# Packed attention operands: term rows spread over every eighth partition, spare rows set to zero, wrapped spans in rising order

## The diff under test

A packing transfer now carries a term of both halves: from all 128 partitions of the parts into the sixteen rows m, m + 8, m + 16, ... Element e of term m stands in row 8 e + m of its half, so rows 6 and 7 of every eight are spare. Matmuls contract over all 64 rows of a half; the spare rows are filled with zeros, or with ones in the places that the shift rows meet, by sixteen transfers of 128 KB from a new input of constants, in place of six of 24 KB. A pack is 6 transfers in place of 12. Where a span of queries or keys wraps, its two pieces are taken in rising order of position, so that one strided access takes both as the moving operand; masks, edge constants, blending weights and the values' order follow it.

```diff
@@ pack @@
                     if part == s:
-                        for par in range(2):
-                            r = 64 * par + HD * m
-                            eng.dma_start(dst[r:r + HD, :, :], parts[64 * par:64 * par + 64, s, :]).then_inc(loaded, 16)
+                        eng.dma_start(dst[m:P:8, :, :], parts[:, s, :]).then_inc(loaded, 16)
@@ spans @@
-        def halves(m, w):
+        def span64(row, m, w):
+
             lo = 64 * m + 32 * w
-            return ((0, lo, 64),) if lo + 64 <= T else ((0, lo, 32), (32, 0, 32))
+            if lo + 64 <= T:
+                return row[:, lo:lo + 64]
+            return row.rearrange("p (a k) -> p a k", k=32)[:, 0:T // 32:T // 32 - 1, :]
+
+        def parts64(m, w):
+
+            lo = 64 * m + 32 * w
+            return ((0, lo, 64),) if lo + 64 <= T else ((0, 0, 32), (32, lo, 32))
+
+        def span128(row, u):
+
+            if u > 0:
+                return row[:, 64 * u - 64:64 * u + 64]
+            return row.rearrange("p (a k) -> p a k", k=64)[:, 0:NU:NU - 1, :]
@@ scores0 @@
-                            r = slice(64 * par, 64 * par + SPLIT)
+                            r = slice(64 * par, 64 * par + 64)
                             o = bank[par][64 * blk:64 * blk + 64, j * P:(j + 1) * P]
                             w_, k = Q0[b][r, 4 * hf + j, q0:q0 + 64], K0[b]
-                            if q0 == 0:
-                                te.matmul(o[:, 0:64], w_, k[r, 4 * hf + j, T - 64:T], start=False, stop=True, skip_group_check=True)
-                                ins = te.matmul(o[:, 64:128], w_, k[r, 4 * hf + j, 0:64], start=False, stop=True, skip_group_check=True)
-                            else:
-                                ins = te.matmul(o, w_, k[r, 4 * hf + j, q0 - 64:q0 + 64], start=False, stop=True, skip_group_check=True)
+                            ins = te.matmul(o, w_, span128(k[r, 4 * hf + j, :], q0 // 64), start=False, stop=True, skip_group_check=True)
@@ scores1 (logits1 likewise, with q and k exchanged) @@
-                            r = slice(64 * par, 64 * par + SPLIT)
-                            for q_to, q_at, q_n in halves(m, w):
-                                for k_to, k_at, k_n in halves(m, w):
-                                    o = bank[par][64 * w + q_to:64 * w + q_to + q_n, 64 * pr + k_to:64 * pr + k_to + k_n]
-                                    ins = te.matmul(o, q[r, pr, q_at:q_at + q_n], k[r, pr, k_at:k_at + k_n],
-                                                    start=not masked, stop=True, skip_group_check=True)
+                            r = slice(64 * par, 64 * par + 64)
+                            for to, lo, n in parts64(m, w):
+                                ins = te.matmul(bank[par][64 * w + to:64 * w + to + n, 64 * pr:64 * pr + 64], q[r, pr, lo:lo + n],
+                                                span64(k[r, pr, :], m, w), start=not masked, stop=True, skip_group_check=True)
@@ sync_program @@
+            def spare_rows(n, *buffers):
+                for rows, ones_first in buffers:
+                    sp.dma_start(rows[6:P:8, :, :], a["spare"][ones_first].bitcast(BF16)).then_inc(spare_in[n], 16)
+                    sp.dma_start(rows[7:P:8, :, :], a["spare"][0].bitcast(BF16)).then_inc(spare_in[n], 16)
...
                     for s in range(3):
-                        r = 64 * par + SPLIT + s
+                        r = 64 * par + 8 * s + 6
                         sp.dma_start(q2pk[r:r + 1, :, :], sh3[64 + 32 * par:96 + 32 * par, s, :]).then_inc(f.q2ld, 16)
...
             load_blob("masks")
-            for kp in K0[0:3]:
-                for par in range(2):
-                    sp.dma_start(kp[64 * par + SPLIT:64 * par + SPLIT + 3, :, :], a["ones3"].bitcast(BF16)).then_inc(ones_in, 16)
+            spare_rows(0, (K0[0], 1), (Q0[0], 0))
             load_blob("third")
             load_blob("edges")
             pack0(0, 0)
+            spare_rows(1, (K0[1], 1), (Q0[1], 0))
+            spare_rows(2, (K0[2], 1), (q2pk, 0))
...
                     if s == at(5, 0):
+                        sp.wait_ge(f.sum, NU * B)
+                        sp.wait_ge(f.vp, B)
+                        spare_rows(3, (K1[1], 0), (Q1[2], 0))
                         sp.wait_ge(f.spread, B)
```

More of the change, by code:

```diff
@@ L27 @@
 ROT = 16
-SPLIT = 6 * HD
 BIG = 1e10
@@ L266, in block_kernel @@
         spread_in = sem("spread_in")
-        ones_in = sem("ones_in")
+        spare_in = [sem(f"spare_rows_in{n}") for n in range(4)]
         made = sem("constants_made")
@@ L485, in q_packed0 @@
         def q_packed0(b):
-            return f.qld, 192 * (b + 1)
+            return f.qld, 96 * (b + 1)
         def k_packed0(b):
-            return (f.kld0, 192) if b == 0 else (f.kld, 192 * b)
-        def halves(m, w):
+            return (f.kld0, 96) if b == 0 else (f.kld, 96 * b)
+        def span64(row, m, w):
             lo = 64 * m + 32 * w
-            return ((0, lo, 64),) if lo + 64 <= T else ((0, lo, 32), (32, 0, 32))
+            if lo + 64 <= T:
[8 more added lines that the diff above has]
+            return row.rearrange("p (a k) -> p a k", k=64)[:, 0:NU:NU - 1, :]
         def tensor_program(te):
@@ L544, in values0 @@
                 misc.take(te, f.v, b + 1)
-                te.matmul(M[0:64, 0:32], xnT[:, b * T + T - 64:b * T + T], W["L0_wv"], start=True, stop=True)
-                te.matmul(M[64:128, 0:32], xnT[:, b * T:b * T + 64], W["L0_wv"], start=True, stop=True)
+                te.matmul(M[0:64, 0:32], xnT[:, b * T:b * T + 64], W["L0_wv"], start=True, stop=True)
+                te.matmul(M[64:128, 0:32], xnT[:, b * T + T - 64:b * T + T], W["L0_wv"], start=True, stop=True)
                 for u in range(1, NU):
@@ L575, in scores0 @@
                 if n == 0:
-                    te.wait_ge(f.qld, 192 * (b + 1))
+                    te.wait_ge(f.qld, 96 * (b + 1))
                     te.wait_ge(*k_packed0(b))
+                    if b < 2:
+                        te.wait_ge(spare_in[b], 64)
                     if b == 0:
@@ L621, in logits0 @@
                 if u == 0:
-                    te.wait_ge(f.q2ld, 288 * (b + 1))
+                    te.wait_ge(f.q2ld, 192 * (b + 1))
                     if b == 0:
-                        te.wait_ge(ones_in, 96)
+                        te.wait_ge(spare_in[2], 64)
                 slots[place].take(te, f.p, NU * b + u + 1)
@@ L632, in logits0 @@
                     for par in range(2):
-                        r = slice(64 * par, 64 * par + SPLIT + 3)
+                        r = slice(64 * par, 64 * par + 64)
                         o = bank[par][:, pr * 64:pr * 64 + 64]
@@ L636, in logits0 @@
                         if u == 0:
-                            te.matmul(o[0:64, :], k[r, pr, T - 64:T], q, start=False, stop=True, skip_group_check=True)
-                            ins = te.matmul(o[64:128, :], k[r, pr, 0:64], q, start=False, stop=True, skip_group_check=True)
+                            te.matmul(o[0:64, :], k[r, pr, 0:64], q, start=False, stop=True, skip_group_check=True)
+                            ins = te.matmul(o[64:128, :], k[r, pr, T - 64:T], q, start=False, stop=True, skip_group_check=True)
                         else:
@@ L698, in values1 @@
                     else:
-                        te.matmul(o[64:96, :], xrT[:, lo + 32:lo + 64], W["L1_wv"], start=True, stop=True)
-                        ins = te.matmul(o[96:128, :], xrT[:, b * T:b * T + 32], W["L1_wv"], start=True, stop=True)
+                        te.matmul(o[64:96, :], xrT[:, b * T:b * T + 32], W["L1_wv"], start=True, stop=True)
+                        ins = te.matmul(o[96:128, :], xrT[:, lo + 32:lo + 64], W["L1_wv"], start=True, stop=True)
                 ins.then_inc(g1.vp, 1)
@@ L705, in scores1 @@
                 if m == 0:
-                    te.wait_ge(g1.qld, 192 * (b + 1))
-                    te.wait_ge(g1.kld, 192 * (b + 1))
+                    te.wait_ge(g1.qld, 96 * (b + 1))
+                    te.wait_ge(g1.kld, 96 * (b + 1))
                     if b == 0:
                         te.wait_ge(in_["edges"], 16)
+                    if b == 1:
+                        te.wait_ge(spare_in[3], 64)
                 slots[place].take(te, g1.mx, NU * b + m + 1)
@@ L748, in logits1 @@
                         for par in range(2):
[L749 to L754, removed]
+                            r = slice(64 * par, 64 * par + 64)
+                            for to, lo, n in parts64(m, w):
+                                ins = te.matmul(bank[par][64 * w + to:64 * w + to + n, 64 * pr:64 * pr + 64], k[r, pr, lo:lo + n],
+                                                span64(q[r, pr, :], m, w), start=False, stop=True, skip_group_check=True)
                 ins.then_inc(g1.sc2, 1)
@@ L1049, in normalise_x @@
                     if c == 2:
-                        dv.wait_ge(f.q2ld, 288 * B)
+                        dv.wait_ge(f.q2ld, 192 * B)
```

(26 more changed lines are left out.)

## The computation

```python
xn = _layernorm(x)
# layer 0: rms-normed q, k; causal window of 64; fitness-weighted scores
attn = einsum('bhtd,bhsd->bhts', q, k) / sqrt(8)
gene_means = mean(sigmoid(attn * mask), -1)
denom = gene_means + 0.5
gene_fitness = 1 / (denom * sum(1 / denom, axis=2, keepdims=True))
attn_w = softmax(attn * mask * gene_fitness[..., None] + (1 - mask) * -1e10)
s = (attn_w @ v_full) @ w_o + b_o
x = x + s * silu(2 * expert_of(xn))          # one expert per token, gelu
xn = _layernorm(x)
# layer 1: layernorm, q, k, v; windows of 64 tokens that start every 32 tokens,
# the overlap of two windows blended with linspace(0, 1); projection, residual, gelu MLP
for i in range(0, S, 32):
    start, end = max(0, i - 16), min(S, i + 48)
    wo = softmax(q[start:end] * 8**-0.5 @ k[start:end].T) @ v[start:end]
x = x + s * silu(expert_of(xn))              # one expert per token, relu
```

## The kernel as it stood

| | before |
|---|---|
| median of 3 runs | 638.12 us |
| profiled execution: time, span | 638.9 us, 637.1 us |
| TensorE matmul busy | 448.0 us (70%), x6638 |
| VectorE busy | 381.1 us (60%) |
| ScalarE busy | 209.9 us (33%) |
| GpSimd busy | 128.9 us (20%) |
| q1, the hardware queue: packets, moved | 40184, 32.15 MB |
| mean granted TensorE clock | 0.737 of full |

### One profiled run, no edit

How to read it: one execution, slowest core, us unless ns; L and a number is a source line. 1 busy time by engine, 2 the same in 40 slices (tenths; PEclk the granted TensorE clock), 3 DMA queues, 4 the chain that set the end, 5 groups by cost and what they waited for, 6 DMA issues and landing times.

```text
span 637.1 us, 15748 instructions
## 1 busy us (share of the span) xinstructions
PE 448.0 (70%) x6638; PEld 320.0 (50%) x6638; DVE 381.1 (60%) x910; ACT 209.9 (33%) x247; POOL 128.9 (20%) x156
## 2 busy tenths in 40 slices
PE   3645854867787854594777858546999888888736
PEld 1632644655575622252544346324778665775524
DVE  5641893349775684679874677327554753454337
ACT  2301440347735731352151232002631126106312
POOL 5257000100010020040504110630100120001361
PEclk9656595779898765575675766555978888779858
DMA  8684038544865035404344151136433633140012
GB/s 237 165 135 164 10 81 168 162 134 133 171 163 160 11 51 69 54 18 75 70 89 56 31 68 20 41 58 222 128 93 107 179 116 104 63 141 21 26 43 66
DMA packets 48749, 62.13 MB, mean 98 GB/s; under 512 B 9380, under 2 KB 40484, under 8 KB 48660
## 3 DMA queue, kind: packets, MB, share of 16 engines
q1 hardware_dynamic: 40184, 32.15, 24.4%
q0 software_dynamic: 8496, 28.99, 16.3%
HBM read 37.13 MB, written 8.06 MB: 71 GB/s over the span
## 4 chain that ended last, share of the span: by engine, by line
PE 38%; DVE 18%; another core or an unknown queue 13%; issue 10%; ACT 7%; SPq 6%; DMA 6%; POOL 2%; DVEq 0%; ACTq 0%
PE ps_turn L393 8%; SPq L303 5%; PE ps_turn L381 4%; DMA xg<-sorted_x 3%; DVE tsum L1179 3%; DVE gm L1176 3%; PE ps_score L753 3%; PE ps_proj L799 3%; PE ps_score L788 2%; PE ps_proj L770 2%; PE ps_score L725 2%; PE ps_proj L655 2%; ACT pT L931 1%; PE ps_proj L664 1%
## 5 line engine op out<-in xcount | busy, mean ns | idle before, releaser
L931 ACT ACTIVATE pT<-ps_score 128x1024 f32<-128x1024 f32 x64 | 65.3, 1023 | 174.6 <-PE ps_score L753 76.3
L1176 DVE TENSOR_REDUCE gm<-ps_score 128x8 f32<-128x1024 f32 x32 | 39.0, 1220 | 48.0 <-ACT pT L922 30.1
L358 POOL DMA_DIRECT2D wblock<-in_L_we x38 | 20.5, 539 | 232.4 <-issue 232.4
L393 PE MATMUL ps_turn<-wblock,xn 128*128 128x128 f32 x368 | 59.0, 327 | 10.3 <-ACT xn L407 9.6
L922 ACT ACTIVATE pT<-ps_score 128x1024 f32<-128x1024 f32 x32 | 32.7, 1023 | 101.8 <-PE ps_score L599 61.1
L393 PEld LDWEIGHTS ps_turn<-wblock,xn 128*128 128x128 f32 x368 | 56.0, 240 | 12.4 <-ACT xn L407 11.3
L381 PE MATMUL ps_turn<-xgT,wblock 128*128 128x128 f32 x368 | 52.0, 299 | 8.6 <-issue 7.1
L381 PEld LDWEIGHTS ps_turn<-xgT,wblock 128*128 128x128 f32 x368 | 48.9, 213 | 11.2 <-issue 9.4
L1280 DVE TENSOR_REDUCE gm<-ps_score 128x16 f32<-128x1024 f32 x32 | 39.0, 1218 | 20.9 <-PE ps_score L725 19.6
L428 DVE TENSOR_TENSOR ys<-ps_turn,wblock 128x256 f32<-128x256 f32 (+1 forms) x24 | 9.9, 411 | 55.7 <-PE ps_turn L393 55.5
L1470 POOL DMA_INDIRECT moe<-sorted_y,pos x32 | 30.8, 961 | 56.2 <-DMA sorted_y<-ys 29.5
(11 more groups left out here) (284 smaller groups left out, 908.0 us busy)
## 6 DMA issues: line engine op xcount, KB each, us to landing
wblock<-in_L_we POOLq DMA_DIRECT2D x38, 578.0 KB, 5.4
wblock<-in_L_we SPq DMA_DIRECT2D x8, 578.0 KB
qT<-xs SPq DMA_DIRECT2D x48, 64.0 KB
q2raw<-xn SPq DMA_DIRECT2D x48, 64.0 KB
xg<-sorted_x SPq DMA_DIRECT2D x22, 128.0 KB, 2.5
sorted_y<-ys SPq DMA_DIRECT2D x22, 128.0 KB, 1.9
eq<-xs SPq DMA_DIRECT2D x36, 64.0 KB
ek<-xl SPq DMA_DIRECT2D x36, 64.0 KB
```

The costliest lines, as they stand in the source:

```text
L393: ins = te.matmul(EX[:, n * P:(n + 1) * P], hT[:, n, c * P:(c + 1) * P], w2[:, 2 * (g % 2) + n, c * D:(c + 1) * D], start=(c == 0), stop=( ...
L931: nc.scalar.activation(pT[:, n % 2, :], SLOT[PLACE["p2", L, b, u]], ACT.Exp).then_inc(s.p, 1)
L1176: nc.vector.tensor_reduce(gmx[b % 2][:, t, :].rearrange("p (a r) -> p a r", a=2)[:, :, 4 * hf:4 * hf + 4], SLOT[PLACE["p1", 0, b, n]].rear ...
```

## Forecast, written ahead of the run

Waits for packed queries and keys were taken to bound the changed parts, VectorE's reductions and expert matmuls the rest. Gains of 8, 5 and 8 us make 21, plus 4 for merged spans, 25: 613 us, between 600 and 628.

## Measured

Change in run time: -5.4%.

The changed kernel takes 604.58 us (median of 4 runs, 598.94 to 606.55) against 638.05 us of the kernel before in the same measurement: a ratio of 0.9463, 95% interval 0.9401 to 0.9525.

The account below looks back on a forecast made before the run.

Parts of the forecast that it names:

- eight rows, eight engines: Packing transfers: the low 64 GB/s read as eight of sixteen engines used, one for each of eight destination rows.
- 0.95 us for a transfer: Packing before the first scores: estimated time of a 64 KB transfer, from 24 transfers between 25.0 and 46.99 us.
- The stop at 247 us: End of first phase, TensorE's 10.14 us wait while packing transfers are issued: about 8 us expected back.
- Issue near 0.61 us for twice the bytes: SyncE's packing: if issue stays near 0.61 us, a six-transfer pack costs 4 us of issue, some 6 of transfer.
- The fitness packs: TensorE's 10.1 us of fitness-pack waits: 8 us expected back, since SyncE is also freed for expert tiles' rows.
- The first scores: Start of the kernel: 5 us expected back, limited by route counting until 41.8 us and the new spare rows.
- The merged spans: Second layer: 256 of 512 32-column matmuls go, 8 us of TensorE, half on the path: 4 us.
- The strongest rival for a slower kernel: Packs gain nothing if issue cost doubles and rows stay on eight engines; spare rows cost up to 10: 645 us, slower 0.03.

## Review

### Why the prediction came out right in size, and which of its steps failed

The forecast was 613 us, range 600 to 628, faster with a chance of 0.82; the kernel took 604.58 us against 638.05. The direction and the place were right. The reason given for the slow transfers failed, and several terms were mis-sized. That the sum of 25 us came near the measured 33 is partly luck: terms that were too high stood beside terms that were too low or missing. Below, the lead is how much earlier than in the kernel before VectorE's maximum over the same score unit starts; it is 33.2 us at the end.

**The main cause.** The packing DMAs wrote eight neighbouring partitions each, and such transfers are slow. Changing in the kernel before nothing but those rows, to every second one of sixteen (same 12 transfers, same bytes, same 48 rows, same matmuls), gave 618.14 us, a ratio of 0.968 (0.9599 to 0.9762): 20 of the 33 us (15 to 26 by the interval). In its profiled execution, the longest of its four runs (625.06 us), 10.2 us of the lead came at the long stop before the fourth batch's scores; where the rest comes from is not placed. While the keys were packed, the DMA engines moved 73 GB/s at a busy share of 0.57 with neighbouring rows and 104 GB/s at 0.36 with every second row. 104 GB/s is the rate of issue, so neighbouring rows were slower than SyncE could issue. Thirty transfers were issued from 229.4 to 249.0 us, and TensorE stopped for 10.14 us until the keys among them had landed; in the last 8 us of that no compute engine worked. The stop is 0.22 us after the change, and 0.31 us with the rows alone changed. The second part is the number of issues: from 12 to 6 transfers a pack, with the rows interleaved both times, the time fell from 611.87 to 604.58 us.

**The step that failed: eight rows, eight engines.** The prediction read the low rate as one DMA engine for each destination row and expected the gain from sixteen rows. With the changed kernel's interleaved rows but only eight to a transfer and 12 transfers, it took 611.87 us; with sixteen rows and 12 transfers (in pieces of 512 bytes in place of 1 KB), 613.55 us. The number of rows made no difference that the runs resolve at twelve transfers a pack; whether they are neighbours did. Whether six transfers of 128 KB, issued at 207 GB/s, would keep up with eight rows was not run. Its 0.95 us for a transfer does not come out of its own figures either: (46.99 - 25.0 - 1) / 24 is 0.87 us, and half of those 24 were issued by GpSimd. The Trainium skill ("DMA: Bandwidth & Descriptors", section "Why a DMA increments its semaphore by 16 and not by 1") states that a transfer runs on the largest number of engines up to 16 that divides both sides' slowest dimension, which would be 8 for the old shape and 16 for the new one. No run here counts the engines, and by the two times that number did not set the rate of twelve transfers. What fits better is the Trainium skill's "SBUF — State Buffer", section "Door 1: The DMA port swizzle": four partitions in a row share one DMA-side port, and the port is chosen by bits 2 to 4 and bit 6 of the partition number. By that rule eight neighbouring rows reach 2 ports, eight at a step of two reach 4, and eight at a step of eight inside one half also 4. The traces agree in order and in the equality of the last two (shares of 0.57, 0.36 and 0.37). No row here shows a port, so ports as the reason are an inference from the layouts.

**The stop at 247 us (8 us expected): right in place, a little low.** The lead grew from 9.5 to 20.0 us there, 10.5 us.

**Issue near 0.61 us for twice the bytes: right.** Six issues took 3.8 us, 0.63 us each.

**The fitness packs (8 us): too high, and for another reason than the rate.** TensorE's waits for them fell from 10.1 to 2.8 us, and with quick rows but 12 issues they were still 11.0 us, so it is the halved issue that took them away. The lead grew by 6.3 us at the first one, against 0.6 us with twelve issues. But by the end of the first phase it was down from 12.1 to 9.5 us, level with the 9.2 us of the kernel with twelve issues and eight interleaved rows. At the third one, beside the fourth batch's scores, six issues are 2 us better than twelve (0.6 us of growth against a loss of 1.4).

**The first scores (5 us): mis-sized at the end.** They came 11.3 us earlier, but two units later the lead was 2.1 us. Between them ScalarE waited 6.1 and 8.0 us ahead of its next two tanh units for a source that the profile calls remote, where the kernel before has 5.7 us ahead of one. What it waited for stays open; no run tried it.

**The merged spans (4 us, from 80 matmuls in 2.48 us): near in size, the reasoning failed.** Where matmuls follow one another, a wrapped unit went only from 2.5 to 2.4 us, although its matmuls fell from 80 to 48. Far more comes off two units where TensorE gets a few matmuls every 0.7 us and the profile shows no releaser: 7.8 to 3.0 us and 8.3 to 4.4 us. In the stretch of the second layer that holds the first of them the lead grew by 5.5 to 6.9 us in the five kernels with merged spans, with the old packs too, and by 1.1 and -0.9 us in the two without. The times agree less: splitting the merged matmuls again raised the time to 613.94 us, by 9.4 us; adding the merge to the kernel before took between nothing (637.97 us, median of ten) and 7 us (ratio 0.9895); adding it to the one with the layout alone took 2.6 us. What it is worth at the end is not settled.

**Left out of the sum.** Between the eighth and the ninth maximum the lead grew by 3.3 us, as it did by 3 to 6 us in every variant, the one with the old packs included; its cause is open. From 29.3 to 33.6 us (maximum 56 to 57) it grew where TensorE is busy nearly throughout. In the kernel before, TensorE stopped for 1.55 us at 470.7 us and then had a granted clock of 0.59, which is mostly the lower level of 1.2 GHz; the changed kernel had no stop there and 0.88 at the same work (start:end, length, PE busy, clock, DMA share, GB/s; before, then after):

```profile
470.00:473.50 3.50, 1.95 (x54) 0.56 0.00 0
...
473.50:478.00 4.50, 4.50 (x26) 0.59 0.02 4
```

```profile
440.00:443.00 3.00, 3.00 (x80) 0.59 0.00 0
...
443.00:447.00 4.00, 4.00 (x34) 0.88 0.08 21
```

The absent stop does not explain the clock. With twelve transfers into eight interleaved rows TensorE had no such stop either, and over the whole stretch its clock was 0.81, as before the change (before, after, then twelve transfers):

```profile
469.71:498.47 28.76, 24.53 (x451) 0.81 0.33 95
...
440.40:464.92 24.52, 21.78 (x419) 0.92 0.42 110
...
443.02:470.49 27.47, 24.68 (x419) 0.81 0.41 102
```

The layout alone had 0.92 there. So some 3 us of the 33, and of the 7.3 us between twelve issues and six, go with the clock of this one stretch, and what set it is not shown.

The strongest rival for a slower kernel was that an issue would double in cost and the spare rows would cost up to 10 us. Neither came: the issue stayed at 0.63 us, and the kernel with twelve transfers and spare rows (611.87 us) was not slower than the one with twelve transfers and none (615.55 us, rows at a step of two).

### What to carry to other kernels

When a DMA that writes few partitions is slow, compare GB/s and busy share of the stretch with the rate of issue: a high share at a low rate means that the transfers, not the issuing engine, are the limit, and then the choice of destination partitions is worth a test before their number. Packed operands need no contiguous rows as long as both operands agree, so a step in the row slice costs nothing elsewhere. When a hypothesis says "more rows", run one kernel with few rows in the new layout too: a run that comes out as predicted does not confirm a mechanism while its neighbour comes out the same. And compare the kernels stage by stage: the same instruction's start in each showed here which edit gained where, when the end times of two small edits did not.

### What was unexpected of the hardware

- Eight neighbouring destination partitions, 1 KB pieces: 65 to 73 GB/s at a DMA share of 0.57 to 0.58. The same transfers into every second or every eighth partition: 104 GB/s at 0.36 to 0.37, limited by issue.
- Issues on SyncE, one behind the other, took 0.63 to 0.65 us each for transfers of 64 KB and of 128 KB alike.
- In units with outputs of 32 partitions, 80 matmuls took 2.5 us and 48 wider ones 2.4 us; a regular unit of 32 matmuls takes 0.45 us. The count of matmuls says little there.
